# First graph layer: the edge-attribute product by TensorE on transposes that ScalarE copies, in place of VectorE

## The edit

`w_ew` is now loaded as two columns, one weight for a lane. TensorE transposes the edge rows in groups of two columns (nine groups a half, four transposes each), ScalarE copies each group from PSUM to SBUF, and TensorE multiplies the copy with `w_ew`; VectorE reads the products from PSUM. ScalarE's program now alternates copies and scaling: in the loop, the copies of half 1, the scaling of half 0, the copies of half 0 of the next turn, the scaling of half 1. SyncE's and GpSimd's programs in `gat_edges` are as they were; `ea_used` is now signalled by TensorE.

```diff
@@ -874,21 +874,22 @@
 def gat_weights(nc, g, s, w, wew):
 
 
-    att = s.sb("att", [P, 3 * D])
+    att = s.sb("att", [P, 2 * D])
     junk = s.sb("junk", [P, D])
     got, dve = s.sem("wgot"), s.sem("wdve")
     with s.block() as block:
         @block.sync
         def _(sp):
             sp.dma_start(w[:, :, 0:D], g.W_func.rearrange("(k p) n -> p k n", p=P)).then_inc(got, 16)
-            sp.dma_start(att[:], g.W_att.rearrange("n o -> (n o)").partition_broadcast(P)).then_inc(got, 16)
-            sp.wait_ge(got, 32)
+            sp.dma_start(att[:], g.W_att[0:2 * D, :].rearrange("n o -> (n o)").partition_broadcast(P)).then_inc(got, 16)
+            with nc.allow_non_contiguous_dma("a weight for a lane"):
+                sp.dma_start(wew[:], g.W_att[2 * D:, :].rearrange("(k p) o -> p (k o)", p=P)).then_inc(got, 16)
+            sp.wait_ge(got, 48)
 
         @block.vector
         def _(v):
             ln = Links(v, dve)
-            v.wait_ge(got, 32)
-            ln.mark(v.tensor_copy(wew[:], att[:, 2 * D:]))
+            v.wait_ge(got, 48)
             for k in range(2):
                 for j in range(2):
                     ln.link(v.tensor_tensor_reduce(junk[:], w[:, k, 0:D], att[:, j * D:(j + 1) * D], 1.0, 0.0,
@@ -904,7 +905,12 @@
     zg = [s.sb(f"zg{h}", [P, BC, W]) for h in range(2)]
     ob = [s.sb(f"ob{h}", [P, BC, W]) for h in range(2)]
     ix = [s.sb(f"ix{h}", [P, BC], U32) for h in range(2)]
-    ew = s.sb("ew", [P, BC])
+    eat = [s.sb(f"eat{k}", [P, 2, 2, P]) for k in range(2)]
+    pt = [s.ps(f"pt{k}") for k in range(2)]
+    pw = [s.ps(f"pw{h}") for h in range(2)]
+    groups = [range(k, min(k + 2, BC)) for k in range(0, BC, 2)]
+    NG = len(groups)
+    turned, copied, dotted = s.sem("turned"), s.sem("copied"), s.sem("dotted")
     sc = s.sb("sc", [P, BC])
     lk = s.sb("lk", [P, BC])
     mb = [s.sb(f"mb{h}", [P, BC + 1]) for h in range(2)]
@@ -954,26 +960,51 @@
             for h in range(2):
                 pool.wait_ge(z_got[h], 16 * BC * turns)
 
+        @block.tensor
+        def _(pe):
+            for h in range(2):
+                pe.sem_inc(ea_used[h], 1)
+            pe.sem_inc(dotted, 2)
+            with pe.Fori(0, turns) as i:
+                for h in range(2):
+                    pe.wait_ge(ea_got[h], (i + 1) * 16)
+                    pe.wait_ge(scored[h], i + 1)
+
+                    def turn(gi):
+                        n = h * NG + gi
+                        pe.wait_ge(copied, i * (2 * NG) + (n + 1))
+                        for z, c in enumerate(groups[gi]):
+                            for k in range(2):
+                                ins = pe.transpose(pt[n % 2][:, (z * 2 + k) * P:(z * 2 + k + 1) * P], ea[h][:, c, k * P:(k + 1) * P], g.ident[:])
+                        ins.then_inc(turned, 1)
+
+                    turn(0)
+                    for gi in range(NG):
+                        n = h * NG + gi
+                        if gi + 1 < NG:
+                            turn(gi + 1)
+                        pe.wait_ge(copied, i * (2 * NG) + (n + 3))
+                        for z, c in enumerate(groups[gi]):
+                            for k in range(2):
+                                ins = pe.matmul(pw[h][:, c:c + 1], eat[n % 2][:, z, k, :], wew[:, k:k + 1],
+                                                start=(k == 0), stop=(k == 1))
+                        ins.then_inc(dotted, 1)
+                    pe.sem_inc(ea_used[h], 1)
+
         @block.vector
         def _(v):
             ln = Links(v, dve)
             for h in range(2):
                 v.sem_inc(scored[h], 1)
                 v.sem_inc(done[h], 1)
-                v.sem_inc(ea_used[h], 1)
             ln.mark(v.memset(mb[1][:], 0.0))
             ln.link(v.memset(ob[1][:, BC - 1, :], 0.0))
             with v.Fori(0, turns) as i:
                 ln.enter(i, 2 * (8 + BC))
                 for h in range(2):
                     cols = bass.ds((i * 2 + h) * BC, BC)
-                    v.wait_ge(ea_got[h], (i + 1) * 16)
-                    for k in range(BC):
-                        ins = v.tensor_tensor_reduce(ea[h][:, k, :], ea[h][:, k, :], wew[:], 1.0, 0.0,
-                                                     ALU.mult, ALU.add, ew[:, k:k + 1])
-                    ins.then_inc(ea_used[h], 1)
-                    v.wait_ge(ea_used[h], i + 2)
-                    ln.link(v.tensor_tensor(sc[:], ew[:], sdst[:, cols], ALU.add))
+                    v.wait_ge(dotted, i * (2 * NG) + ((h + 1) * NG + 2))
+                    ln.link(v.tensor_tensor(sc[:], pw[h][:, 0:BC], sdst[:, cols], ALU.add))
                     v.wait_ge(z_got[h], (i + 1) * (16 * BC))
                     ln.link(v.tensor_tensor(sc[:], sc[:], zg[h][:, :, D], ALU.add))
                     ln.mark(v.tensor_copy(mb[h][:, 0:1], mb[1 - h][:, BC:BC + 1]))
@@ -1012,15 +1043,35 @@
         def _(act):
             for h in range(2):
                 act.sem_inc(weighed[h], 1)
-            with act.Fori(0, turns) as i:
-                for h in range(2):
-                    act.wait_ge(scored[h], i + 2)
-                    act.activation(flat(wd[h], BC), flat(wd[h], BC), ACT.Exp).then_inc(weighed[h], 1)
-                    act.wait_ge(weighed[h], i + 2)
-                    act.wait_ge(z_got[h], (i + 1) * (16 * BC))
-                    for k in range(BC):
-                        act.activation(zg[h][:, k, 0:D], zg[h][:, k, 0:D], ACT.Copy,
-                                       scale=wd[h][:, 1, k:k + 1]).then_inc(scaled[h], 1)
+            act.sem_inc(copied, 2)
+
+            def copy(i, h):
+                for gi in range(NG):
+                    n = h * NG + gi
+                    wide = len(groups[gi]) * 2 * P
+                    act.wait_ge(turned, i * (2 * NG) + (n + 1))
+                    act.wait_ge(dotted, i * (2 * NG) + (n + 1))
+                    act.activation(eat[n % 2][:].rearrange("p z k m -> p (z k m)")[:, 0:wide], pt[n % 2][:, 0:wide],
+                                   ACT.Copy).then_inc(copied, 1)
+
+            def weigh(i, h):
+                act.wait_ge(scored[h], i + 2)
+                act.activation(flat(wd[h], BC), flat(wd[h], BC), ACT.Exp).then_inc(weighed[h], 1)
+                act.wait_ge(weighed[h], i + 2)
+                act.wait_ge(z_got[h], (i + 1) * (16 * BC))
+                for k in range(BC):
+                    act.activation(zg[h][:, k, 0:D], zg[h][:, k, 0:D], ACT.Copy,
+                                   scale=wd[h][:, 1, k:k + 1]).then_inc(scaled[h], 1)
+
+            copy(0, 0)
+            with act.Fori(0, turns - 1) as i:
+                copy(i, 1)
+                weigh(i, 0)
+                copy(i + 1, 0)
+                weigh(i, 1)
+            copy(turns - 1, 1)
+            weigh(turns - 1, 0)
+            weigh(turns - 1, 1)
 
 
 def l0_gnn(nc, g):
@@ -1031,7 +1082,7 @@
     with Stage(nc, "g0") as s:
         last = s.sb("last", [P, W])
         with Stage(nc, "g0e") as s1:
-            wew = s1.sb("wew", [P, D])
+            wew = s1.sb("wew", [P, 2])
             sdst = s1.sb("sdst", [P, C])
             sdn = s1.sb("sdn", [P, NB, 1])
             keep = s1.sb("keep", [P, C])
```

## The program it belongs to

```python
z = h @ W_func
w_src, w_dst, w_ew = (W_att[:d], W_att[d:2 * d], W_att[2 * d:])
e = (z @ w_src)[edge_src] + (z @ w_dst)[edge_dst] + edge_w @ w_ew
e = leaky_relu(e, negative_slope=0.01)
m = segment_max(e, edge_dst)
ex = exp(e - m[edge_dst])
den = segment_sum(ex, edge_dst)
agg = segment_sum(ex / den[edge_dst] * z[edge_src], edge_dst)
```

## Baseline

| what | value |
|---|---|
| time, median of 3 runs | 5686.24 us (5683.19 to 5686.58) |
| profiled execution: its span | 5682.7 us |
| busy over the span | PE 39%, PEld 29%, DVE 60%, ACT 27%, POOL 53% |
| first product on VectorE starts / last one starts (L972) | 272.0 / 1312.4 us |
| last store of the sums is issued (L928) | 1325.1 us |
| GpSimd gathers, L952, x782 | 769.1 us busy, 984 ns each |
| VectorE products, L972, x782 | 274.8 us busy, 419 ns each |
| VectorE running sums, L999, x782 | 380.7 us busy, 487 ns each |
| ScalarE scaling, L1022, x782 | 316.9 us busy, 494 ns each |

### Profiler output for the unedited kernel

One profiled execution on the slowest core, in us unless ns is written; L12 is line 12 of the kernel. 1 busy time (PEld: TensorE's weight loads), 2 busy tenths in 40 slices (PEclk: granted clock), 3 DMA queues, 4 the chain that ended last, 5 costly groups with the idle time before them and its releaser, 6 DMA issues. The chain is left out here.

```text
span 5682.7 us, 52469 instructions
## 1 busy us (share of the span) xinstructions
PE 2189.9 (39%) x8512; PEld 1622.7 (29%) x8512; DVE 3396.1 (60%) x10686; ACT 1560.4 (27%) x4562; POOL 3000.8 (53%) x3137
## 2 busy tenths in 40 slices
PE   0400000003319986554455442310466655656400
PEld 0300000002117753333333332110445544445300
DVE  4466777776892246999999997685322222222217
ACT  1133333331003312555555552102122212222100
POOL 3477777775000005666666664203377777777750
PEclk9755555556659997555555555655578887878755
DMA  2478878884008004555555552000311111111115
GB/s 78 101 271 301 292 288 296 300 299 135 24 9 356 0 26 141 187 190 189 184 187 190 191 184 87 21 0 27 68 31 39 42 39 38 39 35 42 35 49 193
DMA packets 248173, 739.70 MB, mean 130 GB/s; under 512 B 85474, under 2 KB 140556, under 8 KB 218412
## 3 DMA queue, kind: packets, MB, share of 16 engines
q1 hardware_dynamic: 111596, 487.98, 22.9%
q0 software_dynamic: 121760, 237.55, 15.3%
q10 hardware_dynamic: 14752, 13.51, 0.8%
HBM read 459.94 MB, written 278.91 MB: 130 GB/s over the span
## 5 line engine op out<-in xcount | busy, mean ns | idle before, releaser
L1938 POOL DMA_INDIRECT x1l_ge<-rtable,x1l_ix x1024 | 976.2, 953 | 328.4 <-issue 302.0
L1563 POOL DMA_INDIRECT g1e_kv<-kvtable,g1e_ix x782 | 814.3, 1041 | 261.4 <-issue 224.2
L952 POOL DMA_INDIRECT g0e_zg<-ztable,g0e_ix x782 | 769.1, 984 | 262.7 <-issue 225.8
L1585 PE MATMUL g1e_pe<-g_wedge,g1e_eat 64*128 64x128 f32 x1564 | 417.2, 441 | 626.4 <-ACT g1e_eat L1602 621.3
L1585 PEld LDWEIGHTS g1e_pe<-g_wedge,g1e_eat 64*128 64x128 f32 x1564 | 349.6, 323 | 723.4 <-ACT g1e_eat L1602 717.9
L1616 ACT ACTIVATE g1e_kv<-g1e_kv,g1e_wd 128x32 f32<-128x32 f32 x2346 | 502.1, 307 | 4.9
L2079 PE MATMUL x1l_ph<-x1l_xt,x1r_w 128*128 128x320 f32 x1280 | 386.2, 462 | 251.2 <-ACT x1l_ht L2123 250.6
L761 PE MATMUL car_pr<-car_diag,g_ones 128*128 128x128 f32 x24 | 9.5, 501 | 1227.5 <-DVE car_diag L716 1227.5
L999 DVE SCALAR_TENSOR_TENSOR g0e_ob<-g0e_ob,g0e_wd,g0e_zg 128x256 f32<-128x256 f32 x782 | 380.7, 487 | 71.3 <-ACT g0e_zg L1022 12.7
L2089 PE MATMUL x1l_py<-x1r_w,x1l_ht 128*128 128x256 f32 x1600 | 363.4, 387 | 25.0 <-DVE x1l_yb L1995 25.0
L618 POOL DMA_INDIRECT qfirst<-g1p_q,qs_ai x50 | 49.1, 982 | 603.8 <-DVE qkv_out L1762 602.5
(11 more groups left out here) (433 smaller groups left out, 5275.9 us busy)
## 6 DMA issues: line engine op xcount, KB each, us to landing
gat_sums<-g0e_ob SPq DMA_DIRECT2D x46, 2193.0 KB, 8.3
g0e_ea<-in_edge_attr SPq DMA_DIRECT2D x46, 2176.0 KB, 13.9
msg_sums<-g1e_ob SPq DMA_DIRECT2D x46, 1156.0 KB, 4.2
qfirst<-f_zero SPq DMA_DIRECT2D x46, 1088.0 KB, 27.0
g1e_qd<-qfirst SPq DMA_DIRECT2D x46, 1088.0 KB, 5.1
expert_outputs<-x1l_yb SPq DMA_DIRECT2D x40, 640.0 KB
x1g_y<-expert_outputs SPq DMA_DIRECT2D x10, 2560.0 KB, 9.6
g1e_ea<-in_edge_attr SPq DMA_DIRECT2D x46, 544.0 KB, 4.1
```

Source lines behind the costliest of these rows:

```text
L952: pool.indirect_dma_start(zg[h][:, k, :], None, ztable, bass.IndirectOffsetOnAxis(ap=ix[h][:, k:k + 1], axis=0)).then_inc(z_got[h], 16)
L1563: pool.indirect_dma_start(kv[h][:, k, :, :].rearrange("p a b -> p (a b)"), None, kvtable, bass.IndirectOffsetOnAxis(ap=ix[h][:, k:k + 1], ...
L1585: ins = pe.matmul(pe_[gi][:, z * P:(z + 1) * P], eat[n % 2][:, z * P:(z + 1) * P], wedge[:], start=True, stop=True)
L1938: pool.indirect_dma_start(ge[k][:, c, :], None, table, bass.IndirectOffsetOnAxis(ap=ix[k][:, c:c + 1], axis=0)).then_inc(got[k], 16)
```

## On the chip

Run time went up by 17.7%.

| | before | after |
|---|---|---|
| time, median | 5686.41 us (5683.19 to 5687.35, 4 runs) | 6689.56 us (6688.4 to 6695.18, 4 runs) |
| profiled execution: its span | 5682.7 us | 6687.6 us |
| end of the stage of `gat_edges`, where `carry_in` starts on TensorE, from the span's start | 1334.1 us | 2284.2 us |
| length of the edge loop of the second graph layer (its code is untouched) | 1242.7 us | 1296.7 us |

The ratio is 1.1768, with a 95% interval from 1.1751 to 1.1785: the kernel became 1,003 us slower. Of the 1,004.9 us between the two profiled spans, 950.1 have come up by the end of the stage that was changed, and 54.0 lie in the edge loop of the second graph layer.

What follows compares the result with a forecast made beforehand. GpSimd bounds the old stage; afterwards a serial chain does: 10.8 + 13.9 + 19 = about 44 us a half, over 44 halves, ending the stage 940 us later. 5,686 + 940 = 6,626 us, range 6,540 to 6,720.

Steps and rivals of the forecast that it cites:

- GpSimd bounded the stage, and VectorE's products were off its path: Old `gat_edges` stage: gathers busy 148.5 of 200 us, the rest fixed gaps; VectorE's 8 us of products a half off the path.
- the case that GpSimd still bounds: Load early enough, TensorE at full clock: gathers save 27 us, giving 5,659 us; chance of faster by over 0.2%: 0.02.
- From the exponential to the load's issue, 10.8 us: First link of each half's chain: the edge-row load waits behind the store of summed results, 10.8 us (861.43 to 872.24).
- Landing, 13.9 us: Second link of each half's chain: the edge-row load lands 13.9 us after its issue.
- Product phase, 19 us, at a granted clock of 0.50: Third link: 17 columns transposed and multiplied, with the last copy 19 us, priced from the projection at 1.2 GHz.
- The sum for the stage, 940 us: Stage of `gat_edges`: 44 chained halves of about 44 us make it end near 2,272 us instead of 1,333, 940 later.
- the first exponential: Start of the chain in the changed stage: the first two copy phases were to end near 309 us.
- from the last turn's first scaling to the stage's end: End of the changed stage: after about 2,245 us, the last scaling, sums and store add 27 us.

## Afterwards

### Why the prediction was right, and what it left out

The prediction was 6,626 us with a range of 6,540 to 6,720; 6,690 us were measured. Its mechanism was the one that the runs found; one cost of 54 us was not in it.

**The main cause.** The 1,003 us come mostly from order and not from the amount of work. The new order on ScalarE (copies for half 0 of the next turn before the scaling of half 1) meets the old order in SyncE's program (the load for half 0 behind the store of half 0, which waits until the half is summed). Each half becomes sums, then load, then product, with no overlap: 44.1 us on the mean instead of 22.7. With nothing changed but each load put ahead of the store, the kernel took 5,896 us instead of 6,690, and the stage ended 800 us earlier, of the 950 that the change had added. That is 80% of the whole loss.

**GpSimd bounded the stage, and VectorE's products were off its path.** Right. With the products left out of the old kernel, and one small copy a half in their place, it gained 0.24% (0.14 to 0.34). The prediction put the products at 8 us of VectorE a half; the page before has 274.8 us for 46 halves, 6.0 each. It priced the gain, in the case that GpSimd still bounds, at 27 us, and it was 14: a gather fell from 984 ns to 961, and not to the 950 of the old trace's calm stretches. VectorE's running sums still go on beside the gathers, which take 0.98 us there and 0.95 with VectorE idle, and GpSimd began to wait for VectorE at times, 7.6 us in all. The Trainium skill ("SBUF — State Buffer", "SBUF: two separate sides") describes how a DMA issued from GpSimd can't have its descriptors written while VectorE runs an operation in a mode that takes the port pair the two share. Whether the products ran in such a mode no run here shows, so why they slow a gather stays open.

**From the exponential to the load's issue, 10.8 us.** Measured 10.8 and 11.8 us in turn, as the sums take 8.8 or 10.2 us; the old kernel alternated in the same way. The one half that was read showed the shorter kind: 0.5 us too little on the mean, 22 us over 44 halves.

**Landing, 13.9 us.** Measured 13.3 and 13.8 us in turn from the load's issue to TensorE's start, 0.3 too much on the mean. The store just ahead of it and the gathers beside it are there in both kernels, and the old trace's number could be carried over.

**Product phase, 19 us, at a granted clock of 0.50.** Measured 19.2 us at 0.50. The price came from the projection that does the same pair of operations, two transposes and four product passes, back to back. It holds both the spacing of the instructions and the clock of this kind of work. Halving the product took this term to 9.7 us and left the other two at 10.8 and 13.3.

**The sum for the stage, 940 us.** Measured 950. The three terms add up to 43.7 us a half, which the prediction rounded up to 44; 44.1 were measured. That it came so near is in part luck: the landing was 0.3 us too long and the rounding made up for another 0.3, against 0.5 and 0.2 us too little in the other two terms. The rest is at the ends: the first exponential came 2 us later than forecast, and from the last turn's first scaling to the stage's end it took 31 us and not 27.

**What was left out: 54 us in a stage that nobody touched.** The prediction carried the rest of the kernel over unchanged. The changed VectorE program is shorter, by some 66 instructions as counted from the code, so the edge loop of the second graph layer lies elsewhere in it, and at each return to the loop's first statement VectorE stood still for about 3 us where it was 0.3. In the edge loop's stretch the DMA queue for instructions moved 109 packets instead of 4. With 66 semaphore increments put behind the first layer's loop in the changed kernel, the second layer's loop went back from 1296.7 to 1241.2 us, and the queue to 4 packets. These 54 us are most of the 64 by which the forecast was short. The Trainium skill ("Runtime: NRT & Kernel Launch", "Instruction fetch mechanics") says that a taken branch breaks the sequential prefetch when its target is outside the window held, and that the engine then waits for a fetch; a 3 us wait on the branch target with traffic on that queue, gone when the code is shifted, fits. How far that window reached no run here shows.

**The rest of the loss.** After the loads were moved, the kernel was still 3.6% slower, 204 us. Of these, 55 are the second layer's loop and 150 lie in the stage: 25.9 us a half instead of 22.7, since ScalarE's copies, paced by TensorE, and its scaling stood in series. With ScalarE scaling in portions between the copies as well, and every engine's work the same, the kernel took 5,725 us, and the stage ended 14.5 us earlier than before the change. So neither TensorE's work at 1.2 GHz nor ScalarE's copies had to cost anything in this stage: some 21 us of TensorE work a half fit under GpSimd's 22.7, and what was paid there was order.

### What to carry to other kernels

When a producer moves to another engine, list for each queue that is worked in program order what each transfer stands behind, and lay the new order of use beside it: a load behind a store that waits for a result is harmless while its tile is wanted long after the load has landed, and makes the loop serial when it is wanted before the next result. Price the new work by a stage of the same kernel that already does that pair of operations back to back, and ask first whether the engine that is freed was on the path at all; here the most there was to win was about 0.3%. A change of length in one engine's program can also move the time of loops far behind it, so compare the untouched stages too before a difference is put down to the change.

### What was not expected of the hardware

TensorE's clock stayed low under nearly full load. With the scaling in portions it was busy 385 of 400 us, with weight loads for 375 of them, at a granted clock of 0.50, the 1.2 GHz level, through a window of 400 us in the middle of the stage. In the kernel before, a later stage's stretch of 320- and 256-column products at 99% busy had the full clock:

```profile
1820.00:1900.00 80.00, 79.09 (x336) 61.63 (x335) 24.83 (x61) 25.59 (x50) 0.00 (x0) 1.00 0.07 27
```

The Trainium skill ("TensorE: Matmul & The Clock Gate", "What's actually happening") says that the throttled state is the default and that activity releases it. In this window of transposes and one-column products TensorE was busy 96% of the time, and the granted clock stayed at 0.50.

The place of a loop in VectorE's program was worth 54 us, 1% of the kernel: 21 waits of 3.0 us instead of 0.3, in a stage whose code nobody had touched.
